# Attention scores from 64-row and 32-row strips of the TensorE array, in two shared PSUM banks

**Profiler page.** The page is one execution under the profiler, slowest core; times in us unless marked ns, Lnnn a source line. Parts: engine busy times, 40 slices in busy tenths (PEclk is TensorE's granted clock), DMA queues, the critical chain, the costliest instruction groups (busy, mean ns, idle before and its releaser), DMA issues.

```text
span 1313.0 us, 24107 instructions
## 1 busy us (share of the span) xinstructions
PE 1127.0 (86%) x7685; PEld 1011.0 (77%) x7685; DVE 759.5 (58%) x2073; ACT 519.0 (40%) x1099; POOL 475.6 (36%) x482
## 2 busy tenths in 40 slices
PE   1867999998999998998999999987924899999990
PEld 0655997986887886886887888775814899999990
DVE  4188364748557757757566665557341455555554
ACT  0433645554454454454345345332202233333330
POOL 5470223435445535535435524625430121221120
PEclk9878999989899989999789889886555899999995
DMA  9401000000000000000000000000018511111138
GB/s 183 98 21 45 11 1 9 1 13 18 8 10 19 10 10 19 9 14 15 7 9 15 13 7 5 17 2 13 14 49 210 150 37 41 40 39 42 39 92 233
DMA packets 62944, 52.19 MB, mean 40 GB/s; under 512 B 29071, under 2 KB 57220, under 8 KB 62869
## 3 DMA queue, kind: packets, MB, share of 16 engines
q1 hardware_dynamic: 42003, 35.90, 10.9%
q0 software_dynamic: 11024, 12.83, 3.7%
q10 hardware_dynamic: 9842, 2.57, 1.1%
HBM read 32.69 MB, written 18.48 MB: 39 GB/s over the span
## 4 chain that ended last, share of the span: by engine, by line
PE 41%; issue 17%; POOL 13%; DMA 7%; DVE 3%; ACT 1%; POOLq 0%; DVEq 0%; SPq 0%
PE bank L1565 10%; PE bank L1577 7%; POOL score L744 5%; PE bank L1513 5%; POOL xs_d L754 5%; PE bank L1533 3%; PE bank L1385 3%; PE bank L1431 3%; PE bank L1500 3%; DMA r_d<-h_keep 2%; DMA y_d<-y_row,xt 2%; POOL k2bd L770 2%; PE bank L1422 2%; PE bank L1536 1%; PE bank L1551 1%
## 5 line engine op out<-in xcount | busy, mean ns | idle before, releaser
L744 POOL TENSOR_TENSOR score<-score,smax 96x384 f32<-96x384 f32 x192 | 158.1, 827 | 195.4 <-DVE smax L1184 193.7
L1513 PE MATMUL bank<-v,eT 96*96 96x65 f32 (+1 forms) x1536 | 166.2, 248 | 0.0
L1565 PE MATMUL bank<-xT,w_now 96*128 96x128 f32 (+1 forms) x1296 | 158.9, 280 | 3.2 <-DVE w_now L480 1.8
L1513 PEld LDWEIGHTS bank<-v,eT 96*96 96x96 f32 x1536 | 159.5, 178 | 0.9
L1565 PEld LDWEIGHTS bank<-xT,w_now 96*128 96x128 f32 (+1 forms) x1296 | 156.9, 196 | 4.0 <-DVE xT L1275 4.0
L931 ACT COPY eT<-bank 96x384 f32<-96x384 f32 x192 | 91.2, 475 | 159.7 <-PE bank L1500 157.5
L804 POOL DMA_INDIRECT y_d<-y_row,xt x54 | 51.9, 961 | 245.9 <-DVE y_row L1298 245.9
L1500 PEld LDWEIGHTS bank<-ident,score 96*96 96x96 f32 x768 | 80.3, 133 | 74.4 <-ACT score L935 53.2
L1500 PE MATMUL bank<-ident,score 96*96 96x96 f32 x768 | 103.8, 260 | 29.5 <-ACT score L935 29.3
L1577 PE MATMUL bank<-w_now,hidT 128*128 128x192 f32 x648 | 117.6, 333 | 0.0
L935 ACT ACTIVATE score<-score 96x384 f32<-96x384 f32 x192 | 100.3, 522 | 33.6 <-POOL score L744 33.5
(11 more groups left out here) (239 smaller groups left out, 2127.0 us busy)
## 6 DMA issues: line engine op xcount, KB each, us to landing
experts_w<-in_L_ffn_w SPq DMA_DIRECT2D x16, 576.0 KB
xt<-xs_d SPq DMA_DIRECT2D x54, 97.0 KB, 1.9
r_d<-h_keep SPq DMA_DIRECT2D x8, 279.0 KB
txt_d<-txt_h SPq DMA_DIRECT2D x22, 84.0 KB, 1.7
h_in<-txt_d SPq DMA_DIRECT2D x8, 231.0 KB
last_r<-r_d SPq DMA_DIRECT2D x3, 576.0 KB, 7.1
last_ya<-y_d SPq DMA_DIRECT2D x3, 576.0 KB, 8.8
last_yb<-y_d SPq DMA_DIRECT2D x3, 576.0 KB, 7.6
```

Source lines behind the costliest of these rows:

```text
L744: pool.tensor_tensor(score[:, at], score[:, at], smax[:, at].unsqueeze(2).broadcast_to([SL, UH, SL]), ALU.subtract).then_inc(s["shifted"], 1)
L1513: ins = pe.matmul(z_bank[k % 2][0:SL, h * w:(h + 1) * w], eT[:, k % 2, h * SL:(h + 1) * SL], v[:, g, u * UH + h, :], start=True, stop=True)
L1565: ins = pe.matmul(banks[2 + h][:, j * 128:(j + 1) * 128], w1_now[0:HALF + c, p % 2, c, first:first + 128], xT[0:HALF + c, p % 2, c, :], st ...
```

**Timings so far.**

| what | value |
|---|---|
| time, median of 3 runs | 1315.22 us (1310.74 to 1332.49) |
| profiled execution, its time / its span | 1314.9 us / 1313.0 us |
| TensorE busy / weight loads / VectorE / ScalarE / GpSimd | 1127.0 / 1011.0 / 759.5 / 519.0 / 475.6 us |
| score matmuls of a (L1422), 384 | 84.3 us busy, 344 ns mean |
| score matmuls of b (L1431), 256 | 88.9 us busy, 454 ns mean |
| value matmuls (L1513), 1536 | 166.2 us busy, 248 ns mean |
| mask added (L1181), a alone, 96 | 52.9 us busy, 551 ns mean |
| subtraction on GpSimd (L744), 192 | 158.1 us busy, 827 ns mean |
| chain that ended last, by engine | PE 41%, issue 17%, POOL 13%, DMA 7%, DVE 3%, ACT 1% |
| of that, by line | L744 5%, L1513 5%, L754 5%, L1431 3%, L1422 2%, k2bd L770 2% |

**Reference program.**

```python
# attention a: heads of 64, causal
q = jnp.einsum('bsd,hde->bshe', x, W_Q) + b_Q
k = jnp.einsum('bsd,hde->bshe', x, W_K) + b_K
v = jnp.einsum('bsd,hde->bshe', x, W_V) + b_V
scores = jnp.einsum('bqhe,bkhe->bhqk', q, k) / math.sqrt(D_HEAD)      # D_HEAD = 64
scores = jnp.where(causal[None, None], scores, -jnp.inf)
z = jnp.einsum('bhqk,bkhe->bqhe', jax.nn.softmax(scores, axis=-1), v)
# attention b: heads of 16, not causal
qkv = (h @ qkv_w).reshape(B, S, 3, HEADS, hd).transpose(2, 0, 3, 1, 4)
q, k, v = (qkv[0], qkv[1], qkv[2])
att = jax.nn.softmax(jnp.einsum('bhqd,bhkd->bhqk', q, k) * hd ** (-0.5), axis=-1)   # hd = 16
o = jnp.einsum('bhqk,bhkd->bhqd', att, v).transpose(0, 2, 1, 3).reshape(B, S, D)
```

**Change tried.** Queries and keys of both attentions lie plainly in `qT`, `kT`, `q2T` and `k2T`. Each head has a matmul of its own, four in a unit, on the strip of rows that holds it: 64 rows for a, 32 rows for b, where two heads share a strip and the queries are scaled by `parity`, which is zero on the rows of the other head. The two heads `r = 0, 1` of a pair use different strips and different banks, and a unit fills half of both banks. So the scores of unit k wait until VectorE has read those of unit k-1 (before: k-2). The mask is added over both banks in one instruction. In attention a the four heads lie in another order, which the value matmuls follow.

```diff
+        s_pair = psum("s_pair", [128, 2, 512])
-        k2bd = sb("k2bd", [HALF, HEADS, G, SL])
-        kbd = sb("kbd", [128, PAIRS, G, 2, SL])
+        kT = sb("kT", [128, PAIRS, GT])
-        q2T = sb("q2T", [HALF, SIXES, GT])
+        q2T, k2T = sb("q2T", [HALF, 2, SIXES, GT]), sb("k2T", [HALF, SIXES, GT])
 ...
-                    evacuated(pool, b, "k2", 0)
-                    wide_k = [HALF, HEADS // SIXES, GT]
-                    pool.tensor_tensor(k2bd[:, 0:HEADS // SIXES].rearrange("p h g t -> p h (g t)"), eT[:, 0, :].unsqueeze(1).broadcast_to(wide_k),
-                                       head_rows[:].unsqueeze(2).broadcast_to(wide_k), ALU.mult).then_inc(s["k2_placed0"], 1)
 ...
-                        for j in range(2):
-                            ins = act.activation(kbd[64 * j:64 * j + 64, k, :, j, :], bank[64 * j:64 * j + 64, 0:GT].rearrange("p (g t) -> p g t", g=G),
-                                                 ACT.Identity, bias=bk[64 * j:64 * j + 64, k:k + 1])
-                        ins.then_inc(free, 1)
+                        act.activation(kT[:, k, :], bank[:, 0:GT], ACT.Identity, bias=bk[:, k:k + 1]).then_inc(free, 1)
 ...
-                        act.mul(q2T[:, k, :], bank[0:HALF, 0:GT], DH2 ** -0.5).then_inc(free, 1)
+                        for par in range(2):
+                            ins = act.mul(q2T[:, par, k, :], bank[0:HALF, 0:GT], parity[:, par:par + 1])
+                        ins.then_inc(free, 1)
 ...
-                        act.copy(eT[:, k, :], bank[0:HALF, 0:GT]).then_inc(free, 1)
+                        act.copy(k2T[:, k, :], bank[0:HALF, 0:GT]).then_inc(free, 1)
 ...
-                        for j in range(2 * step, 2 * step + 2):
-                            ins = act.mul(k2bd[:, HEADS // SIXES + j].rearrange("p g t -> p (g t)"), eT[:, 1, :], head_rows[:, j:j + 1])
 ...
-                        dve.tensor_tensor(score[:, k % 4].rearrange("p a b -> p (a b)"), s_bank[k % 2][0:SL, 0:UH * SL],
-                                          (causal if kind == "a" else padded)[:].rearrange("p a b -> p (a b)"), ALU.add).then_inc(s["score_out"], 1)
+                        dve.tensor_tensor(score[:, k % 4].rearrange("p (r j) t -> p r (j t)", r=2), s_pair[0:SL, :, 0:2 * SL],
+                                          (causal if kind == "a" else padded)[:].rearrange("p (r j) t -> p r (j t)", r=2), ALU.add).then_inc(s["score_out"], 1)
 ...
-                at_least(pe, s["score_out"], b.units_before + k - 1)
-                bank = s_bank[k % 2]
-                if kind == "a":
-                    for j in range(2):
-                        c = 2 * u + j
-                        ins = pe.matmul(bank[0:SL, j * 2 * SL:(j + 1) * 2 * SL], qT[:, c, g * SL:(g + 1) * SL],
-                                        kbd[:, c, g].rearrange("p a b -> p (a b)"), start=True, stop=True)
-                else:
-                    if g == 0:
-                        pe.wait_ge(s[f"k2_placed{u}"], b.i)
-
-                    for c in range(SIXES):
-                        first, end = max(u * UH, c * 6), min((u + 1) * UH, (c + 1) * 6)
-                        if first < end:
-                            ins = pe.matmul(bank[0:SL, (first - u * UH) * SL:(end - u * UH) * SL], q2T[:, c, g * SL:(g + 1) * SL],
-                                            k2bd[:, first:end, g, :], start=True, stop=True)
+                at_least(pe, s["score_out"], b.units_before + k)
+                own = slice(g * SL, (g + 1) * SL)
+                if kind == "b" and g == 0 and u < SIXES:
+                    evacuated(pe, b, "q2", u)
+                    evacuated(pe, b, "k2", u)
+                for j in range(2):
+                    for r in range(2):
+                        to = s_pair[0:SL, r, j * SL:(j + 1) * SL]
+                        if kind == "a":
+                            half = slice(64 * r, 64 * r + 64)
+                            ins = pe.matmul(to, qT[half, 2 * u + j, own], kT[half, 2 * u + j, own], start=True, stop=True)
+                        else:
+                            c, two = divmod(2 * u + r, HEADS // (2 * SIXES))
+                            strip = slice(32 * two, 32 * two + 32)
+                            ins = pe.matmul(to, q2T[strip, j, c, own], k2T[strip, c, own], start=True, stop=True)
                 ins.then_inc(s["score_done"], 1)
 ...
+                            at = 2 * (h % 2) + h // 2 if kind == "a" else h
```

More of the change, by code:

```diff
@@ L185, in sem, with psum @@
             return ctx.enter_context(nc.semaphore(name))
-        banks = [ctx.enter_context(nc.psum_tensor(f"bank{k}", [128, 512], F32)) for k in range(8)]
+        def psum(name, shape):
+            return ctx.enter_context(nc.psum_tensor(name, shape, F32))
+        first_banks = [psum(f"bank{k}", [128, 512]) for k in range(2)]
+        s_pair = psum("s_pair", [128, 2, 512])
+        banks = first_banks + [s_pair[:, k] for k in range(2)] + [psum(f"bank{k}", [128, 512]) for k in range(4, 8)]
         ident = sb("ident", [128, 128])
@@ L217, in program @@
         earlier = sb("earlier", [SL, SL])
-        head_rows = sb("head_rows", [HALF, HEADS // SIXES])
+        head_rows, parity = sb("head_rows", [HALF, HEADS // SIXES]), sb("parity", [HALF, 2])
         neg_half = sb("neg_half", [SL, G])
@@ L247, in program @@
         scope[0] = weights_scope
-        kbd = sb("kbd", [128, PAIRS, G, 2, SL])
+        kT = sb("kT", [128, PAIRS, GT])
         nT_lo = sb("nT_lo", [HALF, 2, GT])
         n0 = sb("n0", [SL, G, D])
-        filler = sb("filler", [128, 4 * KP + KP // 128 * D + 2 * KP + 4 * D - PAIRS * G * 2 * SL - 2 * GT - G * D])
+        filler = sb("filler", [128, 4 * KP + KP // 128 * D + 2 * KP + 4 * D - PAIRS * GT - 2 * GT - G * D])
         text_scope = ctx.enter_context(ExitStack())
@@ L340, in program @@
             fill_done fill_free0 fill_free1 fill_free2 fill_free3 score_done score_out smax_done shifted exp_done et_done et_out pv_done zinv_done z_out
-            r_ready r_stored route gap_ready ex_ready k2_placed0 k2_placed1 k2_placed2 pos_ready rows_copied scattered counts_done tables
+            r_ready r_stored route gap_ready ex_ready  pos_ready rows_copied scattered counts_done tables
             tables_ready tails_stored0 tails_stored1 spare_stored zero_rows_ready attn_end moe_ones
@@ L351, in program @@
                 s[f"ln{k}_{n}"] = sem(f"ln{k}_{n}")
-        s_bank, t_bank, z_bank = banks[2:4], banks[4:6], banks[6:8]
+        t_bank, z_bank = banks[4:6], banks[6:8]
         g_bank = banks[0:2] + z_bank
@@ L692, in _ @@
             link(pool.memset(h_in[:], 0.0))
-            link(pool.memset(kbd[:], 0.0))
-            link(pool.memset(head_rows[:], 1.0))
+            link(pool.memset(head_rows[:], DH2 ** -0.5))
             link(pool.affine_select(out=head_rows[:], in_=head_rows[:], compare_op=ALU.is_ge, fill=0.0, base=0,
@@ L698, in _ @@
                                     pattern=[[DH2, HEADS // SIXES]], channel_multiplier=-1))
+            link(pool.tensor_tensor(parity[:], head_rows[:, 0:2], head_rows[:, 2:4], ALU.add))
+            link(pool.tensor_tensor(parity[:], parity[:], head_rows[:, 4:6], ALU.add))
             link(pool.memset(causal[:], 0.0))
@@ L765, in body @@
             def body(b):
-                if b.has_b:
-                    evacuated(pool, b, "k2", 0)
-                    wide_k = [HALF, HEADS // SIXES, GT]
-                    pool.tensor_tensor(k2bd[:, 0:HEADS // SIXES].rearrange("p h g t -> p h (g t)"), eT[:, 0, :].unsqueeze(1).broadcast_to(wide_k),
-                                       head_rows[:].unsqueeze(2).broadcast_to(wide_k), ALU.mult).then_inc(s["k2_placed0"], 1)
                 if b.has_n:
@@ L915, in body @@
                 for step in range(b.steps):
-                    if b.has_b and step < 3:
-                        if step == 0:
-                            evacuated(act, b, "k2", 1)
-                        for j in range(2 * step, 2 * step + 2):
-                            ins = act.mul(k2bd[:, HEADS // SIXES + j].rearrange("p g t -> p (g t)"), eT[:, 1, :], head_rows[:, j:j + 1])
-                        if step != 1:
-                            ins.then_inc(s[f"k2_placed{1 + step // 2}"], 1)
                     k = step - LAG_T
-                    if k == 0 and b.has_b:
-                        act.wait_ge(s["k2_placed0"], b.i)
                     if 0 <= k < len(b.units):
@@ L1240, in _ @@
             dve.wait_ge(s["counts_done"], 1)
-            link(dve.tensor_copy(counts[:], s_bank[0][:, 0:E]))
+            link(dve.tensor_copy(counts[:], s_pair[:, 0, 0:E]))
             link(dve.tensor_tensor(tail_row[:], counts[0:1, :], base_row[0:1, :], ALU.add))
@@ L1512, in body @@
                         for h in range(UH):
-                            ins = pe.matmul(z_bank[k % 2][0:SL, h * w:(h + 1) * w], eT[:, k % 2, h * SL:(h + 1) * SL], v[:, g, u * UH + h, :], start=True, stop=True)
```

(4 more changed lines are left out.)

**Estimate beforehand.** Attention bodies were taken as bound by GpSimd in the first eight steps and TensorE in the sixteen after. Faster scores were to save 13 us and key masks 1 us: 1315 - 14 = 1301 us, range 1265 to 1338.

**Outcome.** The edit cost 2.2% of the run time.

The changed kernel takes 1340.9 us (1336.4 to 1345.2, 4 runs) against 1313.0 us (1310.2 to 1332.5) for the kernel before, a ratio of 1.022 with a 95% interval of 1.017 to 1.027. It is slower by about 2%.

The account below looks back on a forecast made before the run.

Parts of the forecast that it names:

- Take off a third for the tighter wait on the shared banks and for turning the array: Attention stage: a third off the 19 us score gain, for the wait and for switching between strips and whole, leaving 13 us.
- Faster scores bring nothing there: First eight steps of an attention body: GpSimd sets the pace at 2.33 us a step, TensorE has idle time.
- TensorE is busy without a gap, 41.00 of 41.00 us at a granted clock of 0.84: The sixteen steps after the first eight: TensorE sets the pace, VectorE is busy only 24.44 us, scores lie on the path.
- If two strips work at once, a unit should fall to about 0.5 us: Scores of one unit: eight instructions on overlapping strips replace four taking 0.87 us, some 0.3 us less.
- I take 0.15 us as the mean of 16 steps: Mean gain per step after the first eight, partly stopped by VectorE; over 16 steps of 8 bodies, 19 us.
- The key masks that GpSimd and ScalarE no longer build: Mask building, mostly beside the projections while GpSimd waits for maxima: leaving it out gains 1 us in all.
- The strongest way to the other side: Strips run in turn: 0.25 us more for 128 to 192 steps, about 1350 us; slower by over 2% had chance 0.18.

**Why the prediction was wrong.**

The main cause of the slowdown is the tighter wait, and it costs through TensorE's clock: the scores of a unit now wait until VectorE has read those of the unit just before. In the attention stage a body works through 24 steps of one score unit each. In its first eight steps GpSimd sets the pace, and TensorE now stands idle for that read, 0.74 us and more before a unit. In about the first four microseconds of its score units the changed kernel leaves TensorE 2.07 us of work, where the kernel before had 3.06, and the granted clock then falls to 0.5 in every body, for 27 us in six of seven. The kernel took 1340.9 us against 1313.0.

Each part of the change was put into the kernel before by itself, and matmuls whose results nobody reads were added to hold the clock up. The table has one profiled execution of each; the first column of times runs from the first to the seventh body of 24 units:

| kernel | six bodies, us | of that at half clock, us | ratio of the whole time |
|---|---|---|---|
| before | 594.9 | 68 | 1 |
| before, tighter wait | 617.8 | 119 | 1.014 |
| before, half of the score work of the first eight steps left out | 600.2 | 133 | 0.990 |
| before, both of these | 620.5 | 171 | 1.019 |
| changed | 617.2 | 174 | 1.022 |
| before, 17 matmuls added to a body | 577.2 | 17 | 0.974 |
| before, tighter wait, 17 matmuls added | 596.5 | 58 | 0.984 |
| changed, 17 matmuls added | 620.3 | 133 | 1.015 |
| changed, 31 matmuls added, up to the tenth step | 599.7 | 61 | 0.994 |

The wait makes the six bodies 20 to 23 us longer, with full and with halved work. Less work makes them 3 to 5 us longer, though it too lets the clock fall in every body where it was tried. Where the added matmuls kept the clock full through a whole body, it took 95.3 and 95.4 us with the wait and 95.2 and 95.3 us without. And with enough of them the changed kernel, strips, wait and all, took 1313 us beside 1324 for its kernel before, though it did more work.

**"Take off a third for the tighter wait on the shared banks and for turning the array."** This is the step that failed. A third of 19 us, about 6 us, was to pay for the wait and the turning, as a small direct cost. The wait alone, put into the kernel before, cost 18.7 us (1337.2 against 1318.5). At full clock it costs next to nothing, as the bodies of 95 us show; it brought the clock down, and the prediction had no term for that.

**"Faster scores bring nothing there" (the first eight steps).** This is where that term is missing. GpSimd does set the pace there, 2.33 us a step, and I took idle time on TensorE for free and let the clock of the steps behind stand as it was. In the changed kernel the first eight steps went from 14.7 to 16.8 us and more, and the next eight from 18.3 us, where the clock had been full, to about 23. The shorter scores as such did not cost the time: with half of the work of these steps left out and no wait the clock fell in each of these bodies, and the kernel took 0.990 of its kernel before.

**"TensorE is busy without a gap, 41.00 of 41.00 us at a granted clock of 0.84."** I used the mean of a 41 us stretch as if it were the clock. It was some 13 us near 0.5 and the rest near 1.0, and I had read it in the longest of the seven bodies. A row in between the two levels says that the clock changed inside the stretch; I should have asked when, and what came before. The kernel before had such a fall behind the first steps of four of the seven bodies. Adding 17 matmuls in the first steps of a body made it 2.6% faster (1284 us), which shows how much the clock was worth there before anything was changed.

The Trainium skill, "TensorE: Matmul & The Clock Gate", Part 1, says that throttled is the default state of this clock and that activity releases the throttle. The trace agrees as to the fall: 1.00 until 542.0 us, after 2.07 us of work in 4 us, then 0.52 and 0.50. It agrees less as to the release, since TensorE was busy for 11.50 of 11.50 us at 0.50 before the clock came back.

**"If two strips work at once, a unit should fall to about 0.5 us."** The mechanism was right: 0.58 us for eight instructions, where four took 0.87. The same page of the Trainium skill, Part 3, says that a weight load overlaps matmuls in flight only when its row group differs; the eight weight loads of a unit of strips took 0.42 us, those of the value product, all on 96 rows, 0.76 us.

**"I take 0.15 us as the mean of 16 steps."** This was too much, though VectorE capped the plain steps as said: 3.33 us for two of them became 3.22. At full clock the 23 steps from the first unit to the last took 48.5 us in the kernel before with the added matmuls, with the wait and without it, and 48.0 us in the changed kernel with its 31 matmuls, which may hide a little. That is about 0.5 us a body, some 0.02 us a step. The second eight steps alone are 1.1 us shorter with strips (17.2 against 18.3 us), but 0.6 us of that comes with the wait (17.7 us without strips), which loses 0.7 us in the first eight.

**The key masks that GpSimd and ScalarE no longer build, "1 us in all".** Nothing of it is seen: the part of a body that holds the projections took 46.9 us at full clock before and 46.7 to 46.9 after.

**The strongest way to the other side** had the direction and a time near the measured one, in the main for a reason that did not hold: strips in turn, with 0.76 us for a unit. They overlapped. It also counted waiting on VectorE's read, but as a direct cost of some tenths of a microsecond, and not through the clock; that its time came near is luck.

What stays open: what exactly brings the clock down. With the wait alone all seven bodies had 1.9 to 2.1 us of work in their first four microseconds, and the clock fell within 5 us in three of them, later in three and in none of the steps of one. Strips without the tighter wait were not tried, since they would need four score banks and all eight banks are in use. What the wait costs directly while the clock is at half was not separated. The time from the seventh body to the end differs between the profiled executions by up to 16 us and was not followed up.

**What to carry to other kernels.**

Before making a product shorter or a wait tighter, look at how busy TensorE is in the stretches where another engine sets the pace: what is changed there can bring down the clock of what comes next. Whether that costs more than it saves has to be measured, for here the tighter wait cost 1.4% by itself, and half of the work left out nothing. Read the granted clock in short windows, never as the mean of a stage, and find what stood ahead of each fall. A wait that is harmless by the durations can still gather TensorE's idle time into one place, and a few matmuls that nobody reads can be a cheap remedy: they made the kernel before 2.6% faster.

**What the runs showed of the hardware that was not expected.**

- Being busy all the time did not bring the clock back. At 0.50 TensorE was busy for 11.50 of 11.50 us and stayed there; the clock rose at 569.8 us, while the output projection ran, twelve instructions of 192 columns from 566.8 to 570.5 us. In the kernel before TensorE was busy for 14.70 of 14.70 us at 0.51, and the clock rose at 639.8 us, 1.5 us behind the same projection (634.2 to 638.3 us). Why it rose there was not tested.
- The same instructions did not always bring the same clock. The first of the seven bodies is the same in three kernels with the tighter wait, with 2.10 us of work in its first four microseconds; its clock fell after 4 us, after 13 us, and in none of its steps.
- Matmuls on 64 rows held the clock up as well as those on 128 rows: with 17 of either added to a body of the changed kernel, the first eight steps took 13.9 to 15.0 us, and 16.8 us or more without them.
- What lies behind the attention bodies moved the whole time by nearly as much as the edits: from the start of the seventh body to the end the profiled executions took 482 to 499 us, though nearly all of that is the same code in every kernel.
